# A feed-forward gate: its inner layer in token rows, its second product moved from TensorE to VectorE

**Profiler page.** One profiled execution on the slowest core, in us unless ns is written; L12 is line 12 of the kernel. 1 busy time (PEld: TensorE's weight loads), 2 busy tenths in 40 slices (PEclk: granted clock), 3 DMA queues, 4 the chain that ended last, 5 costly groups with the idle time before them and its releaser, 6 DMA issues.

```text
span 709.6 us, 20711 instructions
## 1 busy us (share of the span) xinstructions
PE 617.7 (87%) x7998; PEld 551.3 (78%) x7999; DVE 418.7 (59%) x891; ACT 247.9 (35%) x676; POOL 256.6 (36%) x464
## 2 busy tenths in 40 slices
PE   6779899999999999998999877898988539999994
PEld 6669788898888988987667766888877418999994
DVE  3356766778677777775343374677677382332431
ACT  2233444445445453443333402434345201212120
POOL 3011634526346154361241003132322115766662
PEclk9769999999999999998899877898999859999998
DMA  8101011011110110000000063335353101112210
GB/s 329 31 20 39 20 30 40 10 37 28 28 37 9 37 43 13 0 11 11 1 10 11 20 194 87 111 108 163 101 160 113 38 5 38 48 55 61 56 38 11
DMA packets 23658, 39.13 MB, mean 55 GB/s; under 512 B 3488, under 2 KB 18347, under 8 KB 23486
## 3 DMA queue, kind: packets, MB, share of 16 engines
q1 hardware_dynamic: 20158, 29.40, 14.0%
q0 software_dynamic: 3168, 5.48, 2.7%
q10 hardware_dynamic: 288, 3.63, 1.3%
HBM read 27.76 MB, written 11.74 MB: 56 GB/s over the span
## 4 chain that ended last, share of the span: by engine, by line
PE 49%; DVE 17%; issue 13%; POOL 6%; ACT 6%; DMA 4%; DVEq 3%; SPq 1%; POOLq 0%; ACTq 0%
PE ps L491 7%; PE ps L475 6%; PE ps L846 5%; PE ps L402 5%; PE ps L418 4%; PE ps L860 4%; PE ps L443 3%; DVEq L1357 3%; DMA x_sb<-x_in 2%; PE ps L463 2%; PE ps L427 2%; PE ps L501 2%; DVE col L932 2%; POOL col L1661 2%; DVE big L1180 2%
## 5 line engine op out<-in xcount | busy, mean ns | idle before, releaser
L1659 POOL TENSOR_SCALAR col<-col 108x2 f32<-108x2 f32 x44 | 10.1, 229 | 194.3 <-DVE col L905 194.3
L846 PE MATMUL ps<-kT_all,big 96*128 96x128 f32 (+1 forms) x528 | 63.5, 276 | 1.8 <-DVE big L1340 1.8
L846 PEld LDWEIGHTS ps<-kT_all,big 96*128 96x128 f32 (+1 forms) x528 | 60.7, 191 | 4.1 <-DVE big L1340 4.1
L491 PE MATMUL ps<-kblk,qz 64*108 64x144 f32 x792 | 61.8, 314 | 2.2 <-DVE big L1187 1.2
L1640 ACT ACTIVATE big<-ps 128x384 f32<-128x384 f32 x44 | 21.6, 490 | 110.6 <-PE ps L846 110.6
L491 PEld LDWEIGHTS ps<-kblk,qz 64*108 64x108 f32 x792 | 56.4, 191 | 4.6 <-DVE big L1187 1.4
L475 PE MATMUL ps<-wc,xnT_a 96*36 96x96 f32 (+1 forms) x1056 | 50.5, 252 | 2.1 <-DMA xnT_a<-rel_scratch 2.1
L475 PEld LDWEIGHTS ps<-wc,xnT_a 96*36 96x36 f32 (+1 forms) x1056 | 46.7, 116 | 4.0 <-DMA xnT_a<-rel_scratch 2.5
L443 PE MATMUL ps<-tokc,xg 128*108 128x192 f32 x264 | 47.0, 328 | 1.6 <-DVE xg L959 1.6
L1413 ACT ACTIVATE pTa<-ps 100x432 f32<-100x432 f32 x66 | 30.7, 530 | 47.9 <-PE ps L501 47.6
L860 PE MATMUL ps<-big 128*128 x264 | 46.4, 326 | 0.0
(11 more groups left out here) (218 smaller groups left out, 1405.4 us busy)
## 6 DMA issues: line engine op xcount, KB each, us to landing
x_sb<-x_in SPq DMA_DIRECT2D x22, 324.0 KB, 2.9
big<-moe_in SPq DMA_DIRECT2D x8, 672.0 KB, 5.5
xg<-rel_scratch SPq DMA_DIRECT2D x22, 182.2 KB
wc<-w_in ACTq DMA_DIRECT2D x1, 2834.0 KB, 12.2
rel_scratch<-big SPq DMA_DIRECT2D x6, 445.5 KB
rel_scratch<-xnT_c SPq DMA_DIRECT2D x11, 162.0 KB, 2.0
xnT_a<-rel_scratch SPq DMA_DIRECT2D x11, 162.0 KB, 2.4
h_rows<-hres SPq DMA_DIRECT2D x11, 162.0 KB
```

The costliest lines, as they stand in the source:

```text
L491: last = nc.tensor.matmul(dst, q[rows, i0:i0 + TT], k[rows, :, j0:j0 + NTOK], start=(b == 0), stop=(b == GI - 1))
L846: last = nc.tensor.matmul(bank(u, m // 3)[:, m % 3 * TM:(m % 3 + 1) * TM], w1_now[0:HC + c, u, c, m * 128:(m + 1) * 128], mxT[0:HC + c, u, ...
```

**Old kernel.**

- median of 3 runs: 713.33 us (711.12 to 718.65)
- the profiled execution's own time: 711.47 us
- its span: 709.6 us
- busy share of the span: PE 87%, DVE 59%, ACT 35%, POOL 36%
- TensorE clock granted, mean: 0.929 of full
- embed_out (L986) in two successive loop steps starts at: 250.65 and 279.62 us
- last step and `finish`: up to about 370 us

**Computes.**

```python
gate = jax.nn.softmax(jax.nn.relu(x @ Wg1 + bg1) @ Wg2 + bg2, axis=-1)    # Wg1 192x32, Wg2 32x3
top_w, top_i = jax.lax.top_k(gate, TOPK)                                  # TOPK = 2
top_w = jax.nn.softmax(top_w, axis=-1)
...
w_e = jnp.sum(jax.nn.one_hot(top_i, E, dtype=x.dtype) * top_w[..., None], axis=-2)
combined = (ys * w_e[..., None]).reshape(Bx, Tx, Cx)                      # ys: the three attentions
return combined @ Wp + bp
```

**Patch.** The hidden layer is now computed with tokens in the rows, 108 x 32 for each tile, into free columns of the two banks that hold the embedding. On PE it comes after the values' projection, and it waits for the embedding to be consumed. The second product moves to DVE: it applies the relu and multiplies by a table of the weights in one operation for each tile (3 experts x 32 hidden units in every row), then sums each expert's 33 products, the bias being the 33rd. It then takes the maximum over the experts and subtracts it, which POOL did before. The table is the same in all rows; it is built once, between steps 1 and 2, by DVE, a matmul with ones, and DVE again. ACT no longer copies the logits, and the scores of the feed-forward attention wait for the gate's reads of their banks.

```diff
@@ -192,7 +192,9 @@
         f_q2 = in_big(128, TT)
         f_k2 = in_big(128, TT)
         f_v = in_big(TT, 2, C)
-        f_g1T = in_big(GH + 1, 2, TT)
+        f_gate_w = in_big(TT, E0, GH + 1)
+        f_gate_prod = in_big(TT, 2, E0 * (GH + 1)).rearrange("p u (e k) -> p u e k", e=E0)
+        f_gate_rhs = in_big(GH + 1, E0, GH + 1)
         f_oT = in_big(128, 2, 2, TT)
 
         rel_low = big[0:BP, 0:REL_LOW].rearrange("p (i r x) -> p i r x", i=NTOK, r=4)
...
@@ -527,25 +529,27 @@
             def ffn_project(i):
 
                 pe.wait_ge(xnT_s[1], i + 1)
-                project_wide(bk(7)[0:GH, 0:2 * TT], slab("fg1"), 0, GH, xnT_b).then_inc(sem["f_g1_ps"], 1)
                 for n, name in enumerate(("fq", "fk")):
                     project_halves(bk(3)[:, n * TT:(n + 1) * TT], slab(name), xnT_b)
                 for n, name in enumerate(("fq", "fk")):
                     last = project_wide(bk(2)[:, 2 * n * TT:2 * (n + 1) * TT], slab(name), 0, 128, xnT_b)
                 last.then_inc(sem["f_qk_ps"], 1)
 
-            def ffn_gate_v(i):
-
-                pe.wait_ge(sem["f_g1_ready"], i + 1)
-                for u in range(2):
-                    project_tokens(bk(7)[0:TT, u * C:(u + 1) * C], xnT_b[:, u], slab("fv"))
-                for u in range(2):
-                    last = nc.tensor.matmul(bk(7)[0:TT, 2 * C + u * E0:2 * C + (u + 1) * E0], f_g1T[:, u, :],
-                                            w("fg2")[0:GH + 1, :], start=True, stop=True)
+            def ffn_v(i):
+
+                for u in range(2):
+                    last = project_tokens(bk(7)[0:TT, u * C:(u + 1) * C], xnT_b[:, u], slab("fv"))
                 last.then_inc(sem["f_v_ps"], 1)
+
+            def ffn_gate(i):
+
+                for u in range(2):
+                    last = project_tokens(bk(u)[0:TT, 256:256 + GH], xnT_b[:, u], slab("fg1"))
+                last.then_inc(sem["f_g1_ps"], 1)
 
             def ffn_scores(i):
                 pe.wait_ge(sem["f_copied"], i + 1)
+                pe.wait_ge(sem["f_gate_step"], (i + 1) * GSTEP)
                 pe.wait_ge(sem["f_conv_ready"], i + 1)
                 for m in range(3):
                     for e in range(2):
...
@@ -646,7 +650,12 @@
                 if c is not None:
                     transpose_norm(2, c)
                 if b is not None:
-                    ffn_gate_v(b)
+                    ffn_v(b)
+                if b is not None:
+                    for u in range(2):
+                        if n is not None:
+                            pe.wait_ge(sem["ysum_ready"], n * 2 + u + 1)
+                    ffn_gate(b)
                 if n is not None:
                     embed_square(n)
                 if c is not None:
...
@@ -714,6 +724,11 @@
             pe.wait_ge(sem["w_consts"], 16)
             pe.wait_ge(sem["ones_ready"], 1)
             step(1, 0, None, None)
+            pe.wait_ge(sem["f_gate_table"], 1)
+            nc.tensor.matmul(bk(7)[0:TT, 0:E0 * (GH + 1)], ones[0:GH + 1, 0:TT],
+                             f_gate_rhs.rearrange("p e k -> p (e k)"), start=True, stop=True)\
+                .then_inc(sem["f_gate_table"], 1)
+            pe.wait_ge(sem["f_gate_table"], 3)
             pe.wait_ge(sem["w_late"], 16)
             step(2, 1, 0, None)
             step(3, 2, 1, 0, first=True)
...
@@ -1006,10 +1020,35 @@
                                 ALU.add).then_inc(sem["biased"], 1)
                 centre(i, sem["biased"], i + 1)
 
-            def ffn_gate_hidden(i):
+            def make_gate_table():
+
+                V.tensor_tensor(f_gate_rhs, ident[0:GH + 1, 0:GH + 1].unsqueeze(1).broadcast_to([GH + 1, E0, GH + 1]),
+                                w("fg2")[0:GH + 1, :].unsqueeze(2).broadcast_to([GH + 1, E0, GH + 1]), ALU.mult)\
+                    .then_inc(sem["f_gate_table"], 1)
+                dve.wait_ge(sem["f_gate_table"], 2)
+                table = bk(7)[0:TT, 0:E0 * (GH + 1)].rearrange("p (e k) -> p e k", e=E0)
+                V.tensor_copy(f_gate_w, table)
+                V.tensor_copy(f_gate_prod[:, :, :, GH:GH + 1],
+                              table[:, :, GH:GH + 1].unsqueeze(1).broadcast_to([TT, 2, E0, 1]))\
+                    .then_inc(sem["f_gate_table"], 1)
+                dve.wait_ge(sem["f_gate_table"], 3)
+
+            def ffn_gate(i):
+
+                logits, top = gs[:, :, 0:E0], gs[:, :, 5:6]
                 dve.wait_ge(sem["f_g1_ps"], i + 1)
-                V.tensor_scalar(f_g1T[0:GH], bk(7)[0:GH, 0:2 * TT].rearrange("p (u t) -> p u t", u=2), 0.0, None,
-                                ALU.max).then_inc(sem["f_g1_ready"], 1)
+                for u in range(2):
+                    V.scalar_tensor_tensor(out=f_gate_prod[:, u, :, 0:GH],
+                                           in0=bk(u)[0:TT, 256:256 + GH].unsqueeze(1).broadcast_to([TT, E0, GH]), scalar=0.0,
+                                           in1=f_gate_w[:, :, 0:GH], op0=ALU.max, op1=ALU.mult)\
+                        .then_inc(sem["f_gate_step"], 1)
+                dve.wait_ge(sem["f_gate_step"], GSTEP * i + 2)
+                V.tensor_reduce(logits, f_gate_prod, AX, ALU.add).then_inc(sem["f_gate_step"], 1)
+                dve.wait_ge(sem["f_gate_step"], GSTEP * i + 3)
+                V.tensor_reduce(top, logits, AX, ALU.max).then_inc(sem["f_gate_step"], 1)
+                dve.wait_ge(sem["f_gate_step"], GSTEP * i + 4)
+                V.tensor_tensor(gs[:, :, 8:8 + E0], logits, top.broadcast_to([TT, 2, E0]), ALU.subtract)\
+                    .then_inc(sem["gcentred"], 1)
 
             def ffn_convolve(i):
 
...
@@ -1082,8 +1121,6 @@
                     mask_scores(a)
                 if c is not None:
                     add_residual(c, sem["f_y_ps"], c, 6, sem["h2"], 2)
-                if b is not None:
-                    ffn_gate_hidden(b)
                 if n is not None:
                     pixel_scale(n, 1)
                 if c is not None:
...
@@ -1156,6 +1195,7 @@
             dve.wait_ge(sem["fills_ready"], 6)
             step(1, 0, None, None)
             dve.wait_ge(sem["w_late"], 16)
+            make_gate_table()
             step(2, 1, 0, None)
             step(3, 2, 1, 0, first=True)
             with dve.Fori(1, NP - 3) as i:
...
@@ -1449,13 +1489,9 @@
                 A.activation(f_q2[:], bk(3)[:, 0:TT], ACT.Copy)
                 A.activation(f_k2[:], bk(3)[:, TT:2 * TT], ACT.Copy, scale=scale).then_inc(sem["f_copied"], 1)
 
-            def ffn_gate_v(i, after):
+            def ffn_copy_v(i):
 
                 act.wait_ge(sem["f_v_ps"], i + 1)
-                if after is not None:
-                    act.wait_ge(sem["f_w_ready"], after + 1)
-                A.activation(gs[:, :, 0:E0], bk(7)[0:TT, 2 * C:2 * C + 2 * E0].rearrange("p (u e) -> p u e", u=2),
-                             ACT.Copy).then_inc(sem["f_logits"], 1)
                 A.activation(f_v[:], bk(7)[0:TT, 0:2 * C].rearrange("p (u c) -> p u c", u=2), ACT.Copy)\
                     .then_inc(sem["f_v_copied"], 1)
 
...
@@ -1673,21 +1709,9 @@
             def g1of(n, width=1):
                 return gs[:, :, n:n + width]
 
-            def gate_logits(i):
+            def gate_weights(i):
 
                 at = i * GATE
-                for u in range(2):
-                    pool.wait_ge(sem["f_logits"], i + 1)
-                    plain(pool)
-                    G.tensor_scalar(gs[:, u, 5:6], gs[:, u, 0:1], gs[:, u, 1:2], gs[:, u, 2:3],
-                                    ALU.max, ALU.max).then_inc(sem["gate_step"], 1)
-                pool.wait_ge(sem["gate_step"], at + 2)
-                G.tensor_tensor(g1of(8, E0), g1of(0, E0), g1of(5).broadcast_to([TT, 2, E0]), ALU.subtract)\
-                    .then_inc(sem["gcentred"], 1)
-
-            def gate_weights(i):
-
-                at = i * GATE + 2
                 pool.wait_ge(sem["gexp"], i + 1)
                 G.tensor_tensor(g1of(11), g1of(16), g1of(17), ALU.add).then_inc(sem["gate_step"], 1)
                 pool.wait_ge(sem["gate_step"], at + 1)
...
@@ -1758,15 +1782,12 @@
                     power(2, c)
                 if n is not None:
                     pixel_power(n, 1)
-                if b is not None:
-                    gate_logits(b)
 
             def finish(b, c):
 
                 gate_weights(c)
                 gate_shares(c)
                 power(1, b)
-                gate_logits(b)
                 power(2, c)
                 gate_weights(b)
                 gate_shares(b)
```

More of the change, by code:

```diff
@@ L91, in build @@
             row_max centred exped row_sum pn_ready pt_ps pT_ready o_ps oT_ready y_ps
-            f_qk_ps f_g1_ps f_v_ps f_copied f_v_copied f_g1_ready f_conv_step f_conv_ready f_q0_ready
-            f_logits f_s_ps f_biased f_centred f_exped f_sum f_factor f_pn f_pt_ps
+            f_qk_ps f_g1_ps f_v_ps f_copied f_v_copied f_gate_table f_gate_step f_conv_step f_conv_ready f_q0_ready
```

(21 more changed lines are left out.)

**Outcome.** Change in run time: +1.8%.

The changed kernel takes 724.64 us (median of 20 runs, 714.15 to 732.70), the kernel before 712.21 us in the same comparison (20 runs, 702.05 to 719.06). The ratio is 1.0175, with a 95% interval of 1.0127 to 1.0223: slower, by about 12 us, where 4 us were forecast. The profiled execution is one of the longer ones (730.73 us, span 728.9), so it probably shows more time at the low clock than the median execution has: its mean granted clock is 0.900, that of the 20 executions 0.914.

What follows compares the result with a forecast made beforehand. The pipelined stage was taken as bound by a ring through PE, DVE and embed_out, 28.97 us a step. Plus 4, plus 1, minus 0.9 made about 4 us, a little less likelier: 716.5 us, range 712.5 to 720.

Steps and rivals of the forecast that it cites:

- the slip: Pipelined steps: DVE's new 1.3 us block exceeds embed_out's 0.81 us slack, delaying it 0.5 us in eight steps: 4 us.
- TensorE's savings: Pipelined steps on PE: products of 0.92 and 0.54 us removed, about 1 us added; existing waits swallow the difference.
- the ring: Pipelined stage's 28.97 us cycle: PE scores, DVE masking, centring and probabilities, convolution, second norm, embed_out, xn_a, back to PE.
- The way to the other side that was named: Pipelined stage: block under 0.9 us or embed_out's lateness absorbed, ring keeps its length, PE's savings show: about 711 us.
- building the table of weights: Between two steps while PE waits: building the table costs about 1 us once.
- the finishing part: After the loop: the output product starts some 0.9 us sooner, as PE has less ahead of it.

**Why the prediction was wrong.**

The forecast was slower by 4 us, 716.5 us with a range to 720. It came out slower by 12 us, at 724.64 us.

- **The main cause: TensorE's granted clock falls on the longer wait for xn_a.** The gate's block on VectorE (two products of 96 columns, a sum, a maximum and a subtraction) delays embed_out, the scaling of the next pair's embedding. So the normalized result that TensorE needs next, xn_a, comes later, and TensorE's wait for it grew from 1.18 to 1.69 us in each loop step. About the end of that wait the granted clock went from 1.00 to 0.50 (2.4 to 1.2 GHz) in four of the seven loop steps of the changed kernel's trace, and in none before. This cost 11.4 of the 14.9 us that the seven loop steps gained there. Two throwaway matmuls in that wait, with everything else as changed, kept the clock at 1.00 in the loop and took back 7 of the 12 us by the ratios (1.0175 to 1.0076), 10 by the medians (712.42 beside 710.27 us). The mean granted clock of all executions went with it: 0.914 for the changed kernel, 0.932 with the wait filled, 0.929 for the kernel before.
- The Trainium skill, "TensorE: Matmul & The Clock Gate", section "What's actually happening", says that a gate in front of the array's 2.4 GHz clock follows how busy the engine has been, and that it has two rates only. The trace agrees: steady stretches show 1.00 or 0.50.
- **The step that failed** was that the slip, TensorE's later start, adds 0.5 us a step and nothing else. It took the clock in the loop for given, because the trace before showed 1.00 in every step, and did not ask how near the existing wait was to costing it. In its place the changed kernel's trace shows 3.5 us of slip and 11.4 us of low clock in the seven loop steps.
- **The slip itself came out as sized, in part by luck.** The block was put at 1.3 us and took 1.19, but 0.33 us of idle time follow it that were not in the sum. A slip of 0.5 us was forecast, and undisturbed steps went from 28.97 to 29.53 us. Over the seven steps the slip makes 3.5 us, in the trace with the wait filled as well (205.7 us, where the kernel before needs 202.3). It alone doesn't make the result: with five operations of the block's shapes added to the kernel before, the ratio was 1.0382, and with the wait for xn_a filled as well it was 1.0004 (0.9958 to 1.0050; 1.0035 by the medians).
- **TensorE's savings were lost as forecast.** The short hidden product was gone from ahead of the transposes of xn_b, the normalized rows of an earlier pair, and the wait there grew from 0.15 to 1.00 us. Behind them the sixteen matmuls took 2.17 us, where the values and the short second product had needed 2.0. So the eight added matmuls took 0.70 us (2.17 less 1.47), not the 1 us of the forecast, and the stretch from the values to the next projection's matmuls grew by 0.12 us (1.88 to 2.00) and not by 0.3; by the forecast's own terms, 1 less 0.54, it would have been 0.46. None of this lay on the ring. With the gate's block cut to two copies and TensorE working as changed, the kernel took 712.82 us beside 711.86 (ratio 0.9998, 0.9952 to 1.0043): outside that block the change is worth nothing that this interval of 3 us either way can show.
- **The wait for xn_b is not the cause.** Filling it alone left the kernel at 725.34 us, with the loop's clock at 0.94. And the block alone, in the kernel before, where that wait is 0.15 us, made a ratio of 1.0382 and a clock of 0.94.
- **The way to the other side that was named**, that the lateness is absorbed or the block is shorter than 0.9 us, did not happen.
- The terms for building the table of weights (plus 1 us) and for the finishing part (minus 0.9 us) were not isolated by a run. Where the table is built, the trace shows TensorE's gap ahead of the next transposes at 2.71 us, where it was 1.48, and embed_out starts 2.20 us behind embed_norm, the operation ahead of the block, where it was 1.56. So the table cost 0.6 to 1.2 us there, by an estimate from these figures. The finishing part is open: the clock is at 0.50 for stretches of the last loop-like step or of that part in five of the eight traces, those of the kernel before and of the changed one among them, and hides it. What the changed kernel loses with its wait filled (2.2 us by the medians, 5.4 by the ratio, whose interval is 0.3 to 1.2%) fits the slip of 3.5 us and about a microsecond for the table, but it doesn't prove either.

**What to carry to other kernels.**

A wait of TensorE has two prices: its length, and the clock that it may cost; price the second for every change that lengthens a wait, even by half a microsecond, and look at how long the waits already are. Where a wait can't be removed, throwaway matmuls into a free bank are cheap if they fit inside it: here they won back 7 to 10 us, more than the 3.5 us of the slip itself. And before an operation is moved into another engine's idle time, look at what runs beside it there: VectorE's 648-wide product made a small operation of GpSimd three times as long (0.69 us instead of 0.22).

**What the runs showed of the hardware.**

How TensorE's clock answered to the wait for xn_a, in one profiled execution of each kernel, for the six steady steps of the loop that begin between about 130 and 300 us. "Block" is the gate's five operations on VectorE, xn_a the normalized result that TensorE waits for, xn_b another one, earlier in the step, and weigh_pixels VectorE's 648-wide product, moved behind embed_out:

| kernel | wait for xn_a, us | steps with a fall to 0.50 |
|---|---|---|
| before | 1.11 to 1.18 | 0 of 6 |
| block cut to two copies | 1.22 to 1.28 | 0 of 6 |
| changed, weigh_pixels moved | 1.52 to 1.59 | 4 of 6 |
| changed | 1.66 to 1.69 | 4 of 6 |
| changed, wait for xn_b filled | 1.65 to 1.69 | 4 of 6 |
| block added to the kernel before | 1.69 to 1.76 | 5 of 6 |
| changed, wait for xn_a filled | up to 0.21 | 0 of 6 |
| block added, wait for xn_a filled | up to 0.27 | 0 of 6 |

All 17 falls of this table begin between 0.2 us before the end of a wait for xn_a and 1.8 us after it. Between 1.28 and 1.52 us the steady steps change from never to mostly. It isn't a fixed limit of one wait: equal waits of 1.69 us were followed by a fall in some steps and not in others, and a wait of 1.47 us at 109.58 us in the trace before had none. A fall made a step of the changed kernel 1.7 to 4.8 us longer, three to ten times the 0.5 us by which the wait had grown.

GpSimd's small operations depend on what VectorE does. Its power of a 108x2 column behind embed_norm took 1.30 us before, beside weigh_pixels, and takes 0.70 us in the changed kernel, beside a product that reads one operand from PSUM. With the block cut, and weigh_pixels beside it again, it took 1.36 us. With weigh_pixels moved beside GpSimd's addition, that took 0.69 us instead of 0.22. So 0.60 of the 0.81 us for which embed_out waited before were made by weigh_pixels itself. The rows are the power before, and the addition in the changed kernel:

```profile
278.08 1.30 POOL L1670 TENSOR_TENSOR col<-col,mhalf 108x2 f32<-108x2 f32 x1
```

```profile
198.10 0.22 POOL L1695 TENSOR_SCALAR col<-col 108x2 f32<-108x2 f32 x1 [0.68 <-DVE col L920]
```

The Trainium skill, "SBUF — State Buffer", section "SBUF: two separate sides", says that the two engines share a pair of ports, which a VectorE operation with two SBUF inputs and a GpSimd operation that reads SBUF hold one after the other for a whole instruction; the 0.69 us that end 0.09 us behind VectorE's operation agree with it.
